# Boundary of the second and third scans: the first column's cast in two parts, its last element unprepared, the turned halves reordered

### What does this kernel compute?

```python
def _dir_scan(x, K, reverse):
    if reverse:
        x = x[:, ::-1]
    def step(prev, cur):
        new = cur + jax.nn.relu(_row_conv(prev, K))   # 9 taps along the row, 64 -> 64 channels
        return (new, new)
    first = x[:, 0]
    _, rest = lax.scan(step, first, jnp.moveaxis(x[:, 1:], 1, 0))
    out = jnp.concatenate([first[:, None], jnp.moveaxis(rest, 0, 1)], axis=1)
    if reverse:
        out = out[:, ::-1]
    return out
...
y = jnp.transpose(x, (0, 2, 3, 1))          # x: (8, 64, 64, 64), f32
y = _dir_scan(y, k_td, reverse=False)
y = _dir_scan(y, k_dt, reverse=True)
yt = jnp.swapaxes(y, 1, 2)
yt = _dir_scan(yt, k_lr, reverse=False)
yt = _dir_scan(yt, k_rl, reverse=True)
...
# then group norm, linear attention (elu + 1, 4 heads of 32), 1x1 projection, group norm, + residual
```

### What was edited?

The cast of the first column becomes two: elements 1 to 31 of all partitions, which wait for an earlier row only, and element 0 of partitions 64 to 127. The operation on element 0 of partitions 0 to 63 no longer waits for the cast, as nothing else writes that element now; the memset that used to give it a value for the cast goes. TensorE waits for both casts. The turned halves behind it come in the order (STEPS, 0), (STEPS, 1), (STEPS - 1, 1) instead of (STEPS - 1, 1), (STEPS, 1), with (STEPS, 0) behind the high part of step 1. The high part of step 1 waits for all of them, and the first low state needs no wait for the rows.

```diff
--- before.py
+++ after.py
@@ -470,7 +470,6 @@
             for n in range(2):
                 nc.gpsimd.memset(high_ones[n][:], 1.0).then_inc(ones_ready, 1)
             nc.gpsimd.memset(wqk_low[:], 0.0)
-            nc.gpsimd.memset(images[2][rows_of[0], 0, 0:1], 0.0)
             for n in range(2):
                 nc.gpsimd.memset(merged[n][:, 0:1], float(MERGED_COUNT[n]))
             nc.gpsimd.memset(exp_bias[:], float(np.log(QK)) - 1.0)
@@ -563,6 +562,8 @@
                     pe.wait_ge(w_high_ready[k], 1 if k == 0 else TAPS)
                 first = w_high[:, k, HALO, :]
                 nc.tensor.ldweights(first)
+                if (k, s) == (2, 1):
+                    pe.wait_ge(first_column_cast, 2)
                 pe.wait_ge(high_ready, states(*before_step(k, s)))
                 loaded_product(convolved(k, s), first, high_of(*before_step(k, s)), True)
                 for d in TAP_ORDER[1:]:
@@ -843,7 +844,7 @@
                 if k == 2 and s == 1:
                     dve.wait_ge(columns_turned, 4 * SLABS)
                 if k and s == 1:
-                    dve.wait_ge(row_done, rows(1, STEPS) - 1 if k == 2 else rows(k - 1, STEPS - 1))
+                    dve.wait_ge(row_done, rows(1, STEPS) if k == 2 else rows(k - 1, STEPS - 1))
 
             def high_state(k, s):
 
@@ -887,19 +888,20 @@
                 else:
 
                     dve.wait_ge(columns_turned, 4 * SLABS - 2)
+                    dve.wait_ge(row_done, rows(1, STEPS) - 5)
+                    nc.vector.tensor_copy(high_of(k, 0)[:, 1:J], images[k][:, 0, 1:J]).then_inc(first_column_cast, 1)
+
                     dve.wait_ge(row_done, rows(1, STEPS) - 3)
-                    nc.vector.tensor_copy(high_of(k, 0), images[k][:, 0, :]).then_inc(first_column_cast, 1)
+                    nc.vector.tensor_copy(high_of(k, 0)[rows_of[1], 0:1], images[k][rows_of[1], 0, 0:1])\
+                        .then_inc(first_column_cast, 1)
 
                     dve.wait_ge(conv_done, step_of(1, STEPS))
-                    dve.wait_ge(first_column_cast, 1)
                     nc.vector.scalar_tensor_tensor(
                         out=high_of(k, 0)[rows_of[0], 0:1], in0=convolved(1, STEPS)[rows_of[0], 0:1], scalar=0.0,
                         in1=source_row(1, STEPS)[rows_of[0], 0:1], op0=ALU.max, op1=ALU.add).then_inc(high_ready, 1)
 
             def first_low_state(k):
 
-                if k:
-                    dve.wait_ge(row_done, rows(1, STEPS))
                 dve.wait_ge(high_ready, states(k, 0))
                 nc.vector.tensor_tensor(low_of(k, 0), images[k][:, 0, :], high_of(k, 0), ALU.subtract)\
                     .then_inc(low_ready, 1)
@@ -946,13 +948,13 @@
                     low_state(1, STEPS - 1)
                     turned_half(STEPS - 1, 0)
                     first_state(2)
+                    turned_half(STEPS, 0)
+                    turned_half(STEPS, 1)
                     turned_half(STEPS - 1, 1)
-                    turned_half(STEPS, 1)
                 for s in range(1, STEPS + 1):
                     if s < STEPS or k % 2 == 0:
                         high_state(k, s)
                     if (k, s) == (2, 1):
-                        turned_half(STEPS, 0)
                         first_low_state(2)
                     if k == SCANS - 1:
                         if s > SLAB and s % SLAB == 1:
```

### Where does the old version spend its time?

One profiled execution on the slowest core, in us unless ns is written; L12 is line 12 of the kernel. 1 busy time (PEld: TensorE's weight loads), 2 busy tenths in 40 slices (PEclk: granted clock), 3 DMA queues, 4 the chain that ended last, 5 costly groups with the idle time before them and its releaser, 6 DMA issues.

```text
span 191.5 us, 10748 instructions; the slowest of 8 cores (190.7 to 191.5 us)
## 1 busy us (share of the span) xinstructions
PE 177.6 (93%) x4402; PEld 158.1 (83%) x4402; DVE 131.9 (69%) x834; ACT 107.3 (56%) x391; POOL 94.8 (49%) x326
## 2 busy tenths in 40 slices
PE   6699999999999999899999999999999999999910
PEld 1699999999999999799999998999999778866400
DVE  0766767667667666767676768777777678578871
ACT  2437666534777778634444343445455887975740
POOL 8347576648766744244444444444444300777252
PEclk9999999999999999999999999999999999999995
DMA  6143021310000000000000000030313100000006
GB/s 158 47 111 117 10 72 37 89 24 3 5 3 3 3 7 5 3 3 5 3 3 3 5 3 3 10 81 21 73 31 67 38 0 3 0 2 3 0 0 219
DMA packets 4497, 6.13 MB, mean 32 GB/s; under 512 B 928, under 2 KB 3104, under 8 KB 4448
## 3 DMA queue, kind: packets, MB, share of 16 engines
q1 hardware_dynamic: 4016, 4.86, 9.4%
q10 hardware_dynamic: 432, 0.59, 1.0%
HBM read 3.02 MB, written 1.05 MB: 21 GB/s over the span
## 4 chain that ended last, share of the span: by engine, by line
PE 85%; POOL 4%; DVE 4%; DMA 2%; issue 1%; POOLq 0%; ACT 0%; DVEq 0%
PE bank L554 21%; PE bank L583 15%; PE bank L593 12%; PE bank L570 12%; PE bank L550 8%; PE bank L728 4%; PE bank L797 2%; DMA image<-x 2%; PE bank L699 2%; PE bank L717 2%; POOL rest_ring L428 1%; PE bank L782 1%; PE bank L546 1%; POOL wo_heads L444 1%; PE bank L768 1%
## 5 line engine op out<-in xcount | busy, mean ns | idle before, releaser
L583 PE MATMUL bank<-down_ring,w_low 128*128 128x32 f16 x1260 | 69.5, 176 | 0.1
L428 POOL TENSOR_TENSOR rest_ring<-image,high_ring 128x32 f32<-128x32 f32 x187 | 45.5, 245 | 47.0 <-DVE high_ring L852 46.0
L1114 ACT ACTIVATE down_ring<-high_ring 128x32 f16<-128x32 f16 x189 | 42.8, 227 | 42.0 <-DVE high_ring L852 39.0
L859 DVE SCALAR_TENSOR_TENSOR low_ring<-bank,rest_ring 128x32 f16<-128x32 f32 x187 | 35.9, 192 | 31.6 <-PE bank L593 29.5
L550 PE MATMUL bank<-warm 128*128 128x128 f16 x257 | 55.3, 218 | 0.0
L583 PEld LDWEIGHTS bank<-down_ring,w_low 128*128 128x128 f16 x1260 | 49.5, 96 | 0.2 <-DVE high_ring L852 0.2
L570 PE MATMUL bank<-high_ring,w_high 128*128 128x30 f16 x756 | 47.6, 177 | 0.0
L593 PE MATMUL bank<-low_ring,w_high 128*128 128x30 f16 x756 | 47.6, 177 | 0.0
L554 PE MATMUL bank<-high_ring,w_high 128*128 128x32 f16 x189 | 33.4, 177 | 2.7 <-DVE w_high L932 1.3
L593 PEld LDWEIGHTS bank<-low_ring,w_high 128*128 128x128 f16 x756 | 32.6, 96 | 3.4 <-issue 0.3
L570 PEld LDWEIGHTS bank<-high_ring,w_high 128*128 128x128 f16 x756 | 32.5, 96 | 3.1 <-issue 1.6
(11 more groups left out here) (141 smaller groups left out, 272.2 us busy)
## 6 DMA issues: line engine op xcount, KB each, us to landing
wts<-conv_w SPq DMA_DIRECT2D x4, 320.0 KB, 3.2
image<-x SPq DMA_DIRECT2D x2, 384.0 KB, 4.1
out<-fin SPq DMA_DIRECT2D x2, 256.0 KB, 2.7
out<-fin ACTq DMA_DIRECT2D x2, 256.0 KB, 3.0
low_high<-high_rows SPq DMA_DIRECT2D x6, 64.0 KB, 2.4
low_high<-low_rows SPq DMA_DIRECT2D x6, 64.0 KB, 2.9
high_ones<-high_rows SPq DMA_DIRECT2D x6, 64.0 KB, 2.0
rows_cst<-places SPq DMA_DIRECT2D x1, 256.0 KB, 3.5
```

Of the source, the lines that this page charges most:

```text
L428: nc.gpsimd.tensor_tensor(rest_ring[:, step_of(k, s) % RING, :], source_row(k, s), high_of(k, s), ALU.subtract)\
L583: nc.tensor.matmul(convolved(k, s)[:, to], w_low[:, k, d, :], down_of(*before_step(k, s))[:, of], start=False, stop=False, skip_group_chec ...
L859: nc.vector.scalar_tensor_tensor(out=low_of(k, s), in0=convolved(k, s), scalar=0.0, in1=rest_ring[:, step_of(k, s) % RING, :], op0=ALU.max ...
L1114: act.activation(down_of(k, s), high_of(k, s), ACT.Copy, scale=1.0 / LOW_SCALE).then_inc(down_ready, 1)
```

### How fast was the old version?

| what | value |
|---|---|
| time, median of 3 | 193.63 us (193.3 to 193.66) |
| the profiled execution's own time | 193.29 us |
| its span on the slowest core | 191.5 us (cores: 190.7 to 191.5) |
| busy share of the span | PE 93%, DVE 69%, ACT 56%, POOL 49% |
| chain that ended last | PE 85%, POOL 4%, DVE 4%, DMA 2% |
| GpSimd's memset of the element (L473) | starts at 4.92 us, 0.09 us |
| last memset of GpSimd's set-up; its first rest (L428) | ends at 5.39 us; starts at 6.87 us after 1.48 us idle |

### What was predicted before the run?

The prediction took VectorE to bound the kernel at the boundary. The freed gap, the small cast and the third half summed to +0.1 us, giving 193.72 us, range 193.4 to 194.0.

### Faster or slower?

Run time stayed within half a per cent, up by 0.16%.

The changed kernel took 193.69 us (median of 22 runs, 193.38 to 194.14), the kernel before 193.31 us in the same comparison (median of 22). The ratio is 1.0016 with a 95% interval of 1.0009 to 1.0024: 0.31 us slower, 0.17 to 0.46. The two medians alone are 0.38 us apart; the ratio with its interval is what the text goes by. Of the profiled execution: 193.76 us, span 192.0 us on the slowest core (190.8 to 192.0), against 193.29 us and 191.5 us before.

The account below looks back on a forecast made before the run.

Parts of the forecast that it names:

- What bounds the boundary: Third scan's start: high part of step 1 waits for VectorE's turned halves, not products; moving its start moves the end.
- The removed wait between cast and last element: VectorE at the boundary: removing the wait frees a 0.11 us gap; the first cast may start some 0.06 us sooner.
- the small second cast: VectorE, before the last element: about 0.15 us, without overlapping its neighbours, eats the gap; last element at about 79.0 again.
- The third turned half: Half of the last step, now ahead of the high part of step 1: adds about 0.1 to 0.15 us.
- What was to pay nothing: Low state's slack, as TensorE needs it only after the high products, and GpSimd's memset before 1.48 us idle: no gain.
- The sum: Whole change, counted at the boundary: +0.1 us, bounds -0.05 (both casts overlap fully) and +0.25 (nothing overlaps).
- The boundary's own term: High part of step 1 at the third scan's start: starts at 79.85 us instead of 79.73.
- The clock: TensorE behind the boundary: its lower clock level costs; a theory of the experiments, with no chance given in the prediction.

### Why was the prediction right in direction and range, and short in size?

The main cause: the changed kernel is 0.31 us slower (0.17 to 0.46) because of two things of about equal size. VectorE starts the third scan's first high part 0.155 us later, 0.115 us by the third turned half in front of it and 0.04 us by the second cast; and its instruction stream is one instruction shorter, which puts low states of two steps of the fourth scan on places where VectorE starts 0.07 us late, 0.14 us together.

**What bounds the boundary.** The prediction said that the high part of step 1 waits for VectorE's turned halves and not for products, and that what moves it moves the end. Right: with four more operations in front of it, it came 0.39 us later, and the time rose to 1.0043 of the kernel before (1.0029 to 1.0057), 0.5 us above the changed kernel's 1.0016 by the middle values, which the interval lets be 0.39 us. The stretches behind the high part stayed within 0.02 us, the fourth scan at 35.46 us against the changed kernel's 35.47 us.

**The removed wait between cast and last element.** The prediction said that the wait's 0.11 us gap and an earlier cast are eaten by the small second cast. Right: the cast starts 0.07 us earlier, the small one takes 0.18 us from its start to that of the last element for a single element of 64 partitions, and the last element starts 0.04 us later than before, counted from the turned half ahead of the casts. The prediction also took an operation that starts in other partitions than the one ahead not to overlap it. The rows of the changed kernel agree: the last element starts 0.18 us behind the small cast, but the turned half that reads and writes the same partitions starts 0.08 us behind the last element. The Trainium skill, "VectorE: DVE Perf Modes", section "Two Vector instructions with no wait between them", calls such operations held: they start only when every earlier one has finished. The trace agrees, with 0.18 to 0.25 us between starts for held ones at this boundary and 0.08 to 0.11 us for others.

**The third turned half.** Forecast 0.1 to 0.15 us, measured 0.115 us: with the new order alone in the kernel before, the high part came that much later. Three halves take 0.69 us instead of 0.46 us for two, and 0.10 us of that comes back, since the first of them is now of the kind that overlaps the last element.

**What was to pay nothing.** The prediction gave the earlier low state and the removed memset no value. The low state starts 0.07 us earlier counted from the same half, although the high part is later. TensorE takes the low products behind the high ones, and the earlier start gave back 0.02 us at most: of the steps behind the boundary one is 0.015 us shorter. The memset's removal shows in no row either: with it gone and the old order of halves, the first high part of the kernel starts at 5.9 to 6.6 us, as in the kernel before, and the fourth scan takes the same time.

**The step that failed.** The sum took the boundary for all of the change: +0.1 us with an upper bound of +0.25 us; measured were 0.31 us. The boundary's own term was a little short (0.12 us forecast for the start of the high part, 0.155 us measured). The other half, 0.14 us, was in no term: the change adds a cast and takes two wait instructions away, and so moves everything behind it one place forward in VectorE's stream. That the predicted 193.72 us lies so near the measured 193.69 us is luck: it started from 193.63 us, where the kernel before measured 193.31 us in the comparison. What shows the second part is the changed kernel with a single unneeded wait put back behind the boundary: the high part of step 1 stayed as late as in the changed kernel, but both long steps of the fourth scan were gone, 35.33 us against 35.47 us, and the kernel took 1.0011 (1.0002 to 1.0019) of the time before. With four operations more, the two long steps came one step earlier, on the same numbers of the stream.

**The clock was the best rival and isn't it.** Behind the boundary TensorE stands at its 1.2 GHz level for a few microseconds on most cores of both kernels, after two waits of 0.27 to 0.37 us. Twice as many filling products at the boundary kept it at 2.4 GHz on all cores and left the kernels 0.27 us apart. With the old number the next 8 steps took 4.55 us in both kernels.

What stays open: why VectorE is late at those places. Counted from 0, with its semaphore instructions, the low states that are 0.07 us late without a late product are numbers 443, 827 and 955 of its stream; the differences are 384 and 128, both multiples of 128. Numbers 571 and 699, the multiples between, are high parts in the changed kernel and make no step longer; number 315 is a low state too, but GpSimd's rest is late there, so that it tells nothing. A block of the instruction stream that is refilled would look like that, but no run here shows the refill. The Trainium skill, "Runtime: NRT & Kernel Launch", section "Instruction fetch mechanics", has the instruction memory refilled in blocks of 256 instructions, with the cost of a boundary mostly hidden. The 128 records between 827 and 955 don't fit blocks of 256, as far as the trace records every instruction.

The two parts add up to 0.295 us of 0.31 us; the remainder is within the interval. The mean spans of all cores and runs leave a little more open. With the one wait put back they are 191.30 us against 191.06 us in the kernel before on the same chip, 0.24 us more, where the boundary explains 0.155 us; which row holds the other 0.09 us isn't shown.

### What carries over to other kernels?

Splitting an operation so that most of it can go early pays only if the split-off piece is cheaper than the wait it replaces: on VectorE a piece of one element in other partitions held up the stream for 0.18 us, more than the 0.11 us gap. Where an engine's chain sets the pace, keep work that is needed later behind the operation that another engine waits for; a half moved ahead of it cost 0.115 us, and the earlier low state that it gave was worth 0.02 us at most. And when a difference of 0.1% appears in a stage that the diff doesn't touch, compare step by step and count the engine's instructions before explaining it: one instruction more or less can move delays onto the chain, or off it.

### What did the runs show of the hardware?

- VectorE starts a low state, which waits for TensorE, 0.07 us late when it has number 443, 827 or 955 of VectorE's stream, counted from 0 with its semaphore instructions, on all eight cores. Number 443 is a low state in all nine kernels; 827 and 955 are low states only where the stream is one place shorter or three longer. A semaphore instruction on the same number costs nothing.
- A wait that is long fulfilled isn't free. Added to the low state, it moved the wait for TensorE into the semaphore instruction in front, and the low state then started 0.05 to 0.06 us later, in all three steps that had it.
- Taking TensorE's stay at 1.2 GHz away on all cores shortened 8 steps by 0.07 us in the mean of the cores in the kernel before. The kernel's time doesn't show it (0.9998, 0.9990 to 1.0007), but the interval has room for 0.07 us.
